# A graph layer on eight cores: token order by slot, batch and node, distances in row quadrants, and a new order of work

### What does this kernel compute?

```python
h = relu(layernorm(x))                       # (32, 256, 128)
# content branch, over the node axis
c = relu(bn1(conv1(h)))                      # 1x1 convolution, 128 -> 128
x_conv = relu(bn2(conv2(c)) + h)             # 17 taps, 128 -> 128
# message branch
s = h @ w_se.T + b_se                        # 3 numbers for each node
dist = sq[:, :, None] + sq[:, None, :] - 2 * einsum('bnd,bmd->bnm', s, s)   # sq = sum(s*s)
A = exp(-dist) * mask
x_nmp = A @ relu(h @ w_msg.T + b_msg)
# gates
gi = concat([x_conv, x_nmp]) @ w_ih.T + b_ih
gh = h @ w_hh.T + b_hh
r, z = sigmoid(gi_r + gh_r), sigmoid(gi_z + gh_z)
out = x + (1 - z) * tanh(gi_n + r * gh_n) + z * h
```

### What does the change do?

- The tokens of a core are ordered by slot, batch, node instead of slot, node, batch, and a tap is a step of one column within each batch instead of four columns. The stationary operands of the messages become contiguous slices of h.
- The space coordinates are a product of their own, with batch b in the 32 rows from 32b. The weight holds the three coordinates three times. ScalarE and VectorE make the two distance factors from it, by row-wise scales and biases, in f32 (fp32r before); the distance product of batch b has its K in the same 32 rows.
- The message bias product (one row, plain f32) stands in the warm-up; its high and low parts are gone. The warm-up has 8 + 2 products and fills of 3 and of 1 around the transposes, where it had 14.
- S01, S02 and S13, sums of taps, move from GpSimd to VectorE, as does the addition of h/2 to the residual. h_hi moves from ScalarE to VectorE, and the whole of x_conv is split into high and low parts.
- Banks and the order on all engines are new: distances stand ahead of hidden_n, the exponentials ahead of ghn, and the CON parts of the first gates ahead of the wait for aggregation.

```diff
-WARM_UP = 14
+WARM_UP, WARM_MORE, WARM_FILL = 8, 2, 3
...
-        B_GN = (0, 1)
-        B_OWN, B_PAIR = (7, 0, 7), (2, 3, 2)
-        B_DIST, B_AGG = (4, 5, 6, 1), (0, 4)
-        B_R, B_Z, B_IN = (1, 3, 0), (5, 2, 4), (6, 7, 1)
+        B_GN = (4, 5)
+        B_OWN, B_PAIR = (1, 4, 1), (0, 5, 0)
+        B_DIST, B_AGG = (2, 3, 6, 7), (2, 3)
+        B_R, B_Z, B_IN = (6, 5, 6), (7, 1, 7), (4, 0, 2)
...
         @block.gpsimd
-            pool.wait_ge(s_w2, 16)
-            tap_sum(S01, 0, 1, s01_done)
-            tap_sum(S02, 0, 2, s02_done)
-            tap_sum(S13, 1, 3, s13_done)
...
         @block.scalar
+            act.wait_ge(se_mm, 1)
+            act.activation(s_sq[:], bank[B_SE][:, 0:N_NODE], ACT.Square, bias=vcol[:, V_SE:V_SE + 1]).then_inc(sq_act, 1)
+            act.wait_ge(twice_rows_done, 1)
+            act.wait_ge(base_f_done, 2)
+            act.activation(s_lin[:, 0], bank[B_SE][:, 0:N_NODE], ACT.Identity, bias=base_f[:, 0:1], scale=rows[:, 0:1])\
+                .then_inc(lin_act, 1)
+            act.activation(s_lin[:, 1], bank[B_SE][:, 0:N_NODE], ACT.Identity, bias=base_f[:, 1:2], scale=twice_rows[:, 0:1])\
+                .then_inc(lin_act, 1)
...
+            for b in range(CORE_B):
+                affinity(b)
             for k in range(2):
                 act.wait_ge(gn_mm, k + 1)
                 act.activation(ghn[:, halves(k)], bank[B_GN[k]][:], ACT.Identity, bias=bias_c[:, 5:6], scale=0.5)\
                     .then_inc(gn_act, 1)
-            act.wait_ge(ft_done, 1)
-            for q in (2, 3):
-                last = act.activation(factor_rows(q), feat_t[32 * q:32 * q + 16], ACT.Copy)
-            last.then_inc(fc_done, 1)
...
         @block.vector
+            h_hi_part(0)
+            h_hi_part(1)
+            h_lo_part(0)
+
             dve.wait_ge(s_w2, 16)
+            tap_sum(S01, 0, 1, s01_done)
...
+            for k, row in ((0, 2), (1, 1)):
+                dve.wait_ge(sq_act, 1)
+                dve.wait_ge(lin_act, k + 1)
+                dve.scalar_tensor_tensor(factor[:, k], s_sq[:], minus_rows[:, row:row + 1], s_lin[:, k], ALU.mult, ALU.add)\
+                    .then_inc(factor_done, 1)
...
+            content_lo(2)
+            dve.wait_ge(half_done, 2)
+            dve.wait_ge(s_res, 16)
+            for k in (1, 0):
+                dve.tensor_tensor(res[:, halves(k)], res[:, halves(k)], half_h[:, halves(k)], ALU.add).then_inc(rh_done, 1)
             reset(0)
             candidate(0)
             reset(1)
+            kept(0)
             candidate(1)
-            kept(0)
+            update(0)
             carry(1)
-            update(0)
             carry_sum(1)
             reset(2)
+            kept(1)
+            update(1)
+            carry(2)
+            carry_sum(2)
             candidate(2)
-            kept(1)
-            carry(2)
-            update(1)
-            carry_sum(2)
             kept(2)
             update(2)
...
         @block.tensor
+            def space_points():
+                h_batch = h[:].rearrange("p (m b n) -> p b m n", m=MT, b=CORE_B)
+                for b in range(CORE_B):
+                    o = bank[B_SE][FEAT * b:FEAT * (b + 1), 0:N_NODE]
+                    last = pe.matmul(o.rearrange("p (m n) -> p m n", m=MT), wse_sb, h_batch[:, b], start=True, stop=True)
+                last.then_inc(se_mm, 1)
...
-            def distances(b):
-                at = b * N_NODE
+            def distances():
                 for m in range(MT):
-                    last = pe.matmul(bank[B_DIST[b]][:, m * N_NODE:(m + 1) * N_NODE],
-                                     factor[:, 0, at + m * P:at + (m + 1) * P], factor[:, 1, at:at + N_NODE],
-                                     start=True, stop=True)
-                last.then_inc(di_mm, 1)
+                    for b in range(CORE_B):
+                        at = slice(FEAT * b, FEAT * (b + 1))
+                        last = pe.matmul(bank[B_DIST[b]][:, m * N_NODE:(m + 1) * N_NODE], factor[at, 0, m * P:(m + 1) * P],
+                                         factor[at, 1], start=True, stop=True)
+                        if m == MT - 1:
+                            last.then_inc(di_mm, 1)
...
+            pe.wait_ge(ones_set, 1)
+            warm(WARM_UP)
+            pe.wait_ge(s_row, 16)
+            for q in range(2):
+                message_bias(q)
+            warm(WARM_MORE)
             pe.wait_ge(ident_set, 1)
-            transpose_x(0, 2)
-            transpose_x(1, 1)
+            transpose_x(0, 2, 0)
+            warm(WARM_FILL)
+            transpose_x(1, 1, 1)
             pe.wait_ge(s_first, 16)
             conv1(0)
             conv1(1)
-            pe.wait_ge(bias_set, 1)
-            for q in range(len(MSG_LOTS)):
-                message_bias(q)
-            for q in range(len(MSG_LOTS)):
+            space_points()
+            for q in range(2):
                 messages(q)
...
+            pe.wait_ge(factor_done, 2)
+            pe.wait_ge(lin_act, 2)
+            pe.wait_ge(c1_act, 2)
+            distances()
+            pe.wait_ge(ms_act, 2)
             pe.wait_ge(wg_lo_done, 1)
             for k in range(2):
                 pe.wait_ge(hl_done, k + 1)
                 hidden_n(k)
...
-            pe.wait_ge(fc_done, 2)
-            pe.wait_ge(ms_act, 3)
-            pe.wait_ge(gn_act, 2)
-            for b in range(CORE_B):
-                distances(b)
...
+            gate_part(B_R, 0, G_R, HID, hid, first=True)
+            gate_part(B_Z, 0, G_Z, HID, hid, first=True)
             pe.wait_ge(wg_lo_done, 2)
             pe.wait_ge(xcl_done, 1)
+            pe.wait_ge(own_done, 1)
+            gate_part(B_R, 0, G_R, CON, con)
+            gate_part(B_Z, 0, G_Z, CON, con)
+            gate_part(B_IN, 0, G_N, CON, con, first=True)
             pe.wait_ge(agl_done, 2)
...
+            gate_part(B_R, 0, G_R, AGG, agg, last_=True).then_inc(r_mm, 1)
+            gate_part(B_Z, 0, G_Z, AGG, agg, last_=True).then_inc(z_mm, 1)
+            gate_part(B_IN, 0, G_N, AGG, agg, last_=True).then_inc(in_mm, 1)
```

More of the change, by code:

```diff
@@ L22 @@
 TAPS = 17
-STEP = CORE_B
-PAD = 2 * STEP
-UP, UC = QB + 6 * STEP, QB + 4 * STEP
+PAD = 2
+UP, UC = QN + 6, QN + 4
 N_SUMS = 20
@@ L71, in gnn_layer @@
         ident, ones = sb("ident", [P, P]), sb("ones", [P, P])
-        minus_half, minus_one = sb("minus_half", [P, TILES]), sb("minus_one", [P, TILES])
+        minus_half = sb("minus_half", [P, TILES])
         scale_c, bias_c, tmp_c = sb("scale_c", [P, 2]), sb("bias_c", [P, 6]), sb("tmp_c", [P, 2])
+        rows, minus_rows, twice_rows = sb("rows", [P, FGROUP]), sb("minus_rows", [P, FGROUP]), sb("twice_rows", [P, FGROUP])
+        base_f = sb("base_f", [P, 2])
         xt = sb("xt", [P, TILES, P])
@@ L132, in gnn_layer @@
             sem(n) for n in ("xa_hi_done", "xa_lo_done", "xb_hi_done", "xb_lo_done"))
[L133 to L137, removed]
+        own_mm, pair_mm, own_act, ps_done, base_done, own_done, xc_done, xch_done, xcl_done = (
+            sem(n) for n in ("own_mm", "pair_mm", "own_act", "ps_done", "base_done", "own_done", "xc_done", "xch_done",
+                             "xcl_done"))
+        se_mm, sq_act, lin_act, factor_done, ms_mm, ms_act, di_mm, exp_done, aff_done = (
+            sem(n) for n in ("se_mm", "sq_act", "lin_act", "factor_done", "ms_mm", "ms_act", "di_mm", "exp_done",
                              "aff_done"))
@@ L202, in _ @@
         def _(pool):
[L203 to L210, removed]
+            pool.memset(ident[:], 0.0).then_inc(pool_chain, 1)
+            pool.memset(minus_half[:], -0.5).then_inc(half_set, 1)
+            pool.wait_ge(pool_chain, 1)
             pool.affine_select(out=ident[:], in_=ident[:], compare_op=ALU.not_equal, fill=1.0, base=0,
                                pattern=[[-1, P]], channel_multiplier=1).then_inc(ident_set, 1)
[L213 to L218, removed]
+            pool.wait_ge(rows_done, 1)
+            pool.tensor_scalar(minus_rows[:], rows[:], -1.0, 0.0, ALU.mult, ALU.add).then_inc(minus_rows_done, 1)
+            pool.tensor_scalar(twice_rows[:], rows[:], 2.0, 0.0, ALU.mult, ALU.add).then_inc(twice_rows_done, 1)
+            minus_half1 = minus_half[:].unsqueeze(2)
+            pool.wait_ge(half_set, 1)
             for k in range(2):
@@ L249, in _ @@
[L249 to L267, removed]
+            pool.wait_ge(s_first, 16)
@@ L269, in _ @@
+            pool.wait_ge(twice_rows_done, 1)
+            pool.tensor_scalar(base_f[:, 0:1], vcol[:, V_SE:V_SE + 1], rows[:, 0:1], rows[:, 1:2], ALU.mult, ALU.add)\
+                .then_inc(base_f_done, 1)
+            pool.tensor_scalar(base_f[:, 1:2], vcol[:, V_SE:V_SE + 1], twice_rows[:, 0:1], rows[:, 2:3], ALU.mult, ALU.add)\
+                .then_inc(base_f_done, 1)
             pool.wait_ge(h_done, 2)
-            pool.tensor_scalar(half_h[:], h[:], 0.5, 0.0, ALU.mult, ALU.add).then_inc(half_done, 1)
@@ L271, in _ @@
-            pool.wait_ge(half_done, 1)
```

(87 more changed lines are left out.)

269 lines of the change are left out of this document (102 added, 167 removed).

### What does the profiler show before the change?

How to read it: one execution, slowest core, us unless ns; L and a number is a source line. 1 busy time by engine, 2 the same in 40 slices (tenths; PEclk the granted TensorE clock), 3 DMA queues, 4 the chain that set the end, 5 groups by cost and what they waited for, 6 DMA issues and landing times.

```text
span 58.6 us, 785 instructions; the slowest of 8 cores (57.1 to 58.6 us)
## 1 busy us (share of the span) xinstructions
PE 48.7 (83%) x261; PEld 41.9 (71%) x261; DVE 41.1 (70%) x90; ACT 27.6 (47%) x51; POOL 23.5 (40%) x42
## 2 busy tenths in 40 slices
PE   1999736999999999959999899999939999995000
PEld 1999534526999888829999699988828789992000
DVE  2006978147999999529999999999970404797930
ACT  0440466759215599999702912235800545453300
POOL 4400579499924989989930000000000049300000
PEclk9999997569999999999999999999999999999995
DMA  0688798403996000000000000000000000004022
GB/s 0 188 217 193 230 274 272 205 38 101 363 344 271 0 0 0 0 11 0 0 0 0 6 0 0 0 0 0 0 0 11 0 0 0 0 0 176 3 90 89
DMA packets 1736, 4.52 MB, mean 77 GB/s; under 512 B 194, under 2 KB 1092, under 8 KB 1476
## 3 DMA queue, kind: packets, MB, share of 16 engines
q1 hardware_dynamic: 1440, 4.20, 22.2%
q10 hardware_dynamic: 292, 0.26, 1.6%
HBM read 3.94 MB, written 0.52 MB: 76 GB/s over the span
## 4 chain that ended last, share of the span: by engine, by line
DVE 34%; PE 32%; POOL 14%; issue 8%; DMA 7%; ACT 0%; DVEq 0%; POOLq 0%
PE bank L615 12%; DMA xt<-x_tok 7%; PE bank L647 7%; DVE factor L542 5%; PE bank L635 5%; PE bank L620 4%; DVE mask L430 4%; DVE stats L403 3%; POOL feat L260 3%; DVE base L564 2%; DVE agg_lo L588 2%; DVE wb_lo L426 2%; PE bank L630 2%; POOL rstd L223 2%; DVE xb_lo L426 2%
## 5 line engine op out<-in xcount | busy, mean ns | idle before, releaser
L278 POOL TENSOR_TENSOR half_h<-tz,half_h 128x512 f32<-128x512 f32 x1 | 1.3, 1280 | 17.9 <-ACT tz L319 17.9
L698 PE MATMUL bank<-ones 128*128 128x128 f32 x28 | 5.6, 392 | 1.3 <-DVE two_ones L474 1.3
L698 PEld LDWEIGHTS bank<-ones 128*128 128x128 f32 x28 | 5.5, 303 | 1.3 <-DVE two_ones L474 1.3
L234 POOL TENSOR_TENSOR w_sum<-w_raw 128x512 f32<-128x512 f32 x3 | 4.7, 1586 | 0.7 <-DMA w_raw<-w 0.7
L615 PE MATMUL bank<-xa_hi,wa_hi 128*128 128x256 f32 x14 | 4.0, 287 | 0.6 <-ACT ghn L372 0.6
L615 PE MATMUL bank<-agg_hi,wg_hi 128*128 128x256 f32 (+1 forms) x9 | 3.5, 389 | 1.0 <-DVE agg_lo L588 1.0
L403 DVE BATCH_NORM_STATS2 stats<-xt 128x6 f32<-128x128 f32 x8 | 1.7, 280 | 3.6 <-DMA xt<-x_tok 3.6
L436 DVE SCALAR_TENSOR_TENSOR tr<-tr,ghn 128x256 f32<-128x256 f32 (+1 forms) x3 | 1.6, 520 | 3.7 <-ACT tr L314 3.7
L647 PE MATMUL bank<-first_sb,h 128*128 128x132 f32 x16 | 4.0, 404 | 0.0
L223 POOL TENSOR_TENSOR rstd<-var_eps,minus_half 128x4 f32<-128x4 f32 x2 | 2.1, 1070 | 4.6 <-DVE var_eps L413 4.6
L647 PEld LDWEIGHTS bank<-first_sb,h 128*128 128x128 f32 x16 | 3.8, 328 | 0.2 <-issue 0.2
(11 more groups left out here) (146 smaller groups left out, 151.1 us busy)
## 6 DMA issues: line engine op xcount, KB each, us to landing
w_raw<-w SPq DMA_DIRECT2D x1, 1088.0 KB, 9.6
mask<-mask_t SPq DMA_DIRECT2D x1, 1024.0 KB, 6.6
wg_raw<-wg SPq DMA_DIRECT2D x1, 576.0 KB, 10.5
res<-x_chan SPq DMA_DIRECT2D x1, 512.0 KB, 7.6
xt<-x_tok ACTq DMA_DIRECT2D x2, 128.0 KB, 4.3
xt<-x_tok SPq DMA_DIRECT2D x2, 128.0 KB, 4.1
out<-final SPq DMA_DIRECT2D x1, 256.0 KB, 2.3
out<-final SPq DMA_DIRECT2D x2, 128.0 KB, 1.8
```

Source lines behind the costliest of these rows:

```text
L234: pool.tensor_tensor(w2_sum[:, k], w2_raw[:, a:a + 13:4], w2_raw[:, b:b + 13:4], ALU.add).then_inc(done, 1)
L698: pe.matmul(bank[B_WARM][:, 0:P], ones[:], ones[:], start=True, stop=True)
```

### What were the times without the change?

| What | Value |
|---|---|
| time, median of 3 runs | 60.63 us (60.21 to 62.24) |
| span of the profiled execution, slowest core (core 1) | 58.6 us |
| spans of the eight cores | 57.1 to 58.6 us |
| TensorE busy | 48.7 us (83%) |
| VectorE busy | 41.1 us (70%) |
| ScalarE busy | 27.6 us (47%) |
| GpSimd busy | 23.5 us (40%) |
| granted TensorE clock from 10.0 to 13.5 us | 0.59 |
| granted TensorE clock from 13.5 to 54.0 us | 1.00 |
| first transpose, last matmul ends | 8.27 us, 53.6 us |
| split passes of 256 columns in part 1 of the filter, start to start | 0.117 us |
| hidden_n: 23.83 to 25.5 us | 1.6 us |
| last VectorE operation ends | 56.35 us |
| chain that ended last: VectorE, TensorE, GpSimd | 34%, 32%, 14% |

### Faster or slower?

Run time went up by 0.68%.

Over 20 runs each, the changed kernel took 60.94 us (median) and the kernel before 60.74 us. The ratio is 1.0068, with a 95% interval of 1.0036 to 1.01: two thirds of a per cent slower, where 4.7% less had been forecast. The ratio and its interval leave out executions in which one die ran at a lower clock than the other or which took over 1.5% longer than the kernel's fastest, so they can differ from the quotient of the medians. The profiled execution took 60.31 us, with a span of 58.5 us against 58.6 us before.

The account below looks back on a forecast made before the run. TensorE, its matmuls almost gapless from 8.3 to 53.6 us, was taken as the bound: 3.9 us removed, 1.4 us added, 0.3 us won at the tail, net 2.8 us less. Forecast 57.8 us, 8 in 10 between 56.0 and 60.0 us.

Parts of the forecast that it names:

- The message bias goes ahead of the data: TensorE's message bias product, 0.67 us from start to start, was to leave the path by moving ahead of the data.
- Filled gaps may win back 0.8 us of conv1's half-rate passes: conv1 on TensorE, 3.0 us at a granted clock of 0.59: filled gaps may regain 0.8 of 1.1 us lost.
- Messages, 0.6 us saved for dense weights and four columns fewer: TensorE's 16 message passes, 3.85 us: loading dense slices of h and losing four columns saves perhaps 0.6 us.
- Quadrants overlap: space points 0.9 us, distances no dearer than 1.2 us: TensorE: 8 space passes, 1.9 us in sequence, take 0.9 us; 16 distance passes cost no more than the former 1.2 us.
- The wait for ghn grows to 1.1 us, the waits of 0.29 and 0.96 us go: TensorE's waits: the filter's for ghn grows from 0.60 to about 1.1 us; gaps of 0.29 and 0.96 us vanish.
- Split passes for the last piece's gates save 0.6 us: Last piece's gates on TensorE: three split passes of 0.117 us replace two plain ones, saving 0.6 us.
- The tail may win 0.3 us: After the last matmul, 2.7 us of work and a store: carry operations ahead of the last candidate may win 0.3 us.
- VectorE is mostly beside the path: VectorE's work changes most but was taken to lie mostly beside TensorE's bounding path; no size given.
- The strongest way to the other side: Quadrants don't overlap (1.0 and 2.6 us more) and the clock still falls (0.8): 62.2 us; chance of over 2% slower 0.04.

### Why was the prediction wrong?

The main cause of the measured outcome: the change puts four matmul passes of the message bias, which use one row of the array, into the warm-up, and with them there TensorE stays at its lower level, 1.2 GHz, until 12 or 13 us on two of the eight cores of the profiled execution, the slowest among them, and falls back to it on four others. With the same passes on all 128 rows, and the bias left out, the kernel fell from 1.0068 to 0.9765 of the kernel before. With TensorE's wait for the 0.5 KB bias row also moved out of the warm-up it fell to 0.9553. On the slowest cores the stretch from conv1 to the last matmul became 4.2 us shorter, where the forecast's terms for it come to 2.5 us; 3.0 us of that are lost before conv1 and 1.0 us after the last matmul.

- **"The message bias goes ahead of the data", counted as 0.67 us saved.** This is the step that failed. I took time in the warm-up as free, and gave the stretch ahead of conv1 no term at all. At the lower level the bias passes took 3.71 us on the slowest core, the first transpose started at 9.47 us instead of 8.27 us, 2.6 us after its tile was ready, and conv1 started 3.0 us later than before.
- **"Filled gaps may win back 0.8 us of conv1's half-rate passes".** conv1 did run at full rate (3.03 to 1.90 us, 1.1 us won), but only because on the slowest core the clock had risen just ahead of it. The fills stood at the lower level and stretched the transposes from 2.16 to 3.98 us. So the 1.1 us was luck, and the fills, which were to hold the clock up, did not bring it up. The Trainium skill, "TensorE: Matmul & The Clock Gate", section "Part 1: The HAM clock gate (the "warmup" mystery)", says that "the default state is throttled, and activity releases the throttle". With 128 rows in the bias passes the trace agrees: passes were short by 9.8 us at the latest on all eight cores. With one row the measurement decides: core 2 of the changed kernel had passes without a gap from 1.04 us on and no short ones until 13 us.
- **Messages, 0.6 us saved for dense weights and four columns fewer.** The direction was right and the size too small: 3.85 to 1.89 us, 2.0 us. The weight loads, from h with a stride of four elements before and from dense slices now, took 328 ns each before and 191 ns now, at a granted clock of 1.00 both times. No run took the stride alone.
- **Quadrants overlap: space points 0.9 us, distances no dearer than 1.2 us.** Right: 0.57 us for 8 passes and 1.07 us for 16 passes of 256 columns, where 16 in a row at 0.24 us would take 3.8 us, 3.6 times as long. The Trainium skill, "TensorEngine Tiling (Array Packing)", section "Theoretical Speedup", gives up to four times for a dimension of at most 32; the trace agrees.
- **The wait for ghn grows to 1.1 us, the waits of 0.29 and 0.96 us go.** Right: 1.21 us, and both are gone.
- **Split passes for the last piece's gates save 0.6 us.** About right, as far as the trace tells: the gates with their waits took 1.6 us less, where this and the 0.96 us wait make 1.6 us. No run took it alone.
- **The tail may win 0.3 us.** Wrong in its sign: 2.73 to 3.73 us. I put both carry operations ahead of the last candidate down as a gain, but VectorE was behind, and the candidate, which starts the last tanh, queued for them. With the candidate alone put first the kernel took 0.9928 of the kernel before, against 1.0068. The addition that took 1.21 us beside GpSimd was part of the delay; that share was read from the trace and not run.
- **VectorE is mostly beside the path.** Right up to the last matmul: behind conv1 the slowest core's TensorE has no idle time put down to VectorE. Wrong behind it, as the tail shows.

The strongest way to the other side was half named ("the clock still falls"), priced at 0.8 us, and hung on quadrants that don't overlap. The price was what failed, and the place: conv1 itself ran at full rate on the slowest core, and it was the passes ahead of it that were charged at the lower level, since the clock had not risen there.

With both causes at the front taken away the kernel took 57.15 us where the kernel before took 59.81 us, and with the tail's order 56.60 us. By their ratios that is 58.0 and 57.4 us beside the 60.74 us of the result, against the 57.8 us of the forecast. That this comes so near is partly luck: the messages won 1.4 us more than I had counted, and the tail lost 1.0 us where I had counted 0.3 us won. Neither is a finished kernel, as both leave the message bias out.

### What carries over to other kernels?

A warm-up must be read by pass lengths on all cores, not by the row of the granted clock on one: equal columns that cost twice as much are the lower level. Real work moved into it is not free for standing there: in this kernel four passes that use one row cost 3% of the time, and a wait for half a kilobyte another 2%. When the time is that of the slowest of eight cores, what happens on some cores by chance is paid in nearly every run: here the spans went from 54.5 us up, and each run had a core at 58.5 us or more. And when TensorE's stretch gets 4 us shorter, read VectorE's queue at the end again: the operation that starts the last chain belongs first.

### What did the runs show of the hardware that was not expected?

- Passes over one row in the warm-up went with a clock that rose late or fell again. On cores 2 and 3 of the changed kernel, and on six of eight cores of the kernel before with such passes in its warm-up, the four took 3.7 us and the passes behind them stayed long until 12 us or more. On cores 0, 4, 6 and 7 of the changed kernel they took 1.9 to 2.1 us, and the granted clock read 0.50 from 9.0 to 11.0 us, on core 7 without an idle stretch ahead of the fall. With 128 rows and the same columns all cores had short passes by 9.8 us at the latest, and by 8 us where the warm-up had no idle stretch, and the granted clock read 1.00 from 5.0 to 13.0 us on all eight. Whether it is the rows loaded or the rows read that count was not tried.
- The granted clock read 1.00 on core 2 from 1.0 to 13.4 us, while passes took twice their later time until 13.1 us. The falls behind 7 us on cores 0, 4, 6 and 7 did show in it, as 0.50.
- The message passes' weight loads of 128 x 128 in f32 took 328 ns with a stride of four elements and 191 ns dense, both at a granted clock of 1.00. Groups by line, the kernel before and then the changed one (behind the bar: busy us, mean ns of one):

```profile
L647 PEld LDWEIGHTS bank<-first_sb,h 128*128 128x128 f32 x16 | 3.8, 328 | 0.2 <-issue 0.2
L627 PEld LDWEIGHTS bank<-first_sb,h 128*128 128x128 f32 x16 | 1.9, 191 | 0.4 <-issue 0.4
```
